# Moving the issue of 168 copies from SyncE to ScalarE in an eight-core transformer and state-space kernel

## The chip, the cores and the metric

The kernel runs on 8 cores of one Trainium2 chip. Each core works on its own two sequences of a batch of 16, with all weights, and no core waits for another. The time is that of the slowest core, in microseconds (us) on the device. Each core has TensorE (PE), VectorE (DVE), ScalarE (ACT), GpSimd (POOL) and SyncE (SP), five instruction streams that meet only by semaphores, and DMA engines that carry out the copies which the streams issue.

## The reference

Input: 16 sequences of 256 tokens, 128 wide, float32. In order: a residual 16-head latent attention; a stack of six layers, each windowed attention (16 heads of 64, window 32) and a gated feed-forward part; a state-space layer (a Mamba-2 kind of block); a stack of two layers of windowed attention (8 heads, window 64) and feed-forward; each of the four behind a normalisation and with a residual. One layer of the six-layer stack, cut to what matters:

```python
qkv = shift_tokens(x) @ Wqkv                     # 128 -> 3 * 16 * 64
q, k = l2norm(q) * qs, l2norm(k) * ksc           # per head
q, k = rotary(q, scale), rotary(k, 1 / scale)
# windows of 32 tokens; each looks at itself and at the window before it
bk2, bv2 = look(bk), look(bv)                    # 64 keys, 64 values per window
attn = softmax(mask(q @ bk2.T * 8))
x = x + (attn @ bv2) @ Wo
x = x + (a * gelu(gate)) @ W2 + b2               # a, gate = LN(shift_tokens(x)) @ W1 + b1
```

The values `bv2` of a window are 64 rows: the 32 tokens of the window before and its own 32.

## The kernel before, in words

A core's 512 tokens are four tiles of 128 tokens; a sequence is a block of two tiles, an even one and an odd one. The six-layer stage `lb` walks over 12 blocks (6 layers x 2 sequences), that is 24 tiles `u`. Each engine executes its own written-out order, a string of steps in the table `ORDER`; a step such as `v1.0'` is a letter (the kind), the tile in the block, a part, and as many primes as blocks that it lags behind. Thus work of several blocks is interleaved, and nothing is decided at run time: an engine waits at the head of its stream until the semaphores that its step names have come.

Steps that the change and the prediction touch:

- `Q` (`project`, L1435) on TensorE: one 512-column part of the Q, K and V projection into one of two PSUM banks `proj`. It waits until the part two before it has been taken out of its bank.
- `q` (`squares`, L776) on ScalarE: squares of a Q or K part, for its norm. `r` (`rotate`, L1092 to L1099) on VectorE sums the squares and makes the two rotary products; then the bank of that part is free. GpSimd adds the products (L638), makes the inverse norms and multiplies by them (L651).
- `R` (`turn_qk`, L1442) on TensorE turns a finished Q or K part into a `turn` bank, of which there are two; `r` (`qk_store`) on ScalarE, copying through the helper at L674, empties it.
- `v` (`v_store`, L787) on ScalarE copies a V part from its bank into `v_tile[u % 2]`, with tokens on partitions; two such steps make a tile (`v0.0`, `v0.1` of the even tile, `v1.0'`, `v1.1'` of the odd one), each adds 1 to `v_stored`.
- `build_windows` (L512 to L521): TensorE's value product needs the 64 value rows of a window on one half of the partitions, and three of four windows of a tile lie elsewhere. So copies by DMA bring them from `v_tile` into `v_win[u % 2]`: six for an even tile, eight for an odd one, whose first window also reads the last 32 rows of the even tile. All add to `v_windows[u % 2]`.
- `V` (`values_32`, L1496) on TensorE multiplies the turned probabilities by `v_tile` and `v_win`; it waits for `v_windows`. The V store of the next tile waits for it too, before it overwrites `v_tile`.
- `O` (`turn_o`, L1545) and `o` (`oT_store`, L674) turn the attention's output through the same `turn` banks; `W` (`wo_tile`, into `acc`) is the output projection, behind which the residual, the layer norm and the feed-forward part of the block hang.

SyncE issues all DMAs of the kernel: constants, the weights of two layers ahead of time, and in the six-layer stage, tile by tile, first the copies of `build_windows(u)` and then one piece of the weights of the next layer (for the fourth tile of a layer: the rotary rows, `wo`, `w1`, `w2` in two pieces, and the vectors). What ScalarE has behind the V stores is set by its order, `v0.1 o1.0' z0.7'' q1.0 z0.8'' o1.1'` and `v1.1' q0.0 r1.0' q0.1 r1.1'` (the `z` steps belong to the state-space layer and are there in the last blocks alone).

Of the kernel before, what the change touches and what calls it, by code (L numbers as in the profile page):

```python
# [12 lines left out]
P = 128  # L13
# [3 lines left out]
HD = 64  # L17
PAD = 64
BLK = 64
QB = 32  # L20
# [211 lines left out]
def windows(sems, u):  # L232
    return sems[u % 2], (u // 2 + 1) * 16 * (6 + 2 * (u % 2))
# [17 lines left out]
def build(nc, a, out):  # L251
    ctx = ExitStack()
    with ctx:
        def sb(name, shape, dt=F32):
            return ctx.enter_context(nc.sbuf_tensor(name, shape, dt))
# [96 lines left out]
        v_tile = [sb(f"v_tile{i}", [P, 16, HD + 1]) for i in range(2)]  # L352
        v_win = [sb(f"v_win{i}", [P, 3, 8, HD + 1]) for i in range(2)]
# [84 lines left out]
        @block.sync  # L438
        def _(sp):
            x_dram = a["x"].rearrange("b (u p) d -> p (b u) d", p=P)  # L440
            sp.dma_start(xin[:], x_dram).then_inc(s.x_in, 16)
            for dst, src in ((ident, "c_ident"), (upper, "c_upper"), (strict, "c_strict"), (headmask, "c_headmask")):
                sp.dma_start(dst[:], a[src]).then_inc(s.c_in, 16)
            for dst, src in ((a_wl, A["Wl"]), (a_wq, A["Wq"]), (a_wk, A["Wk"]), (a_wv, A["Wv"]), (a_b, a["a_cols"])):
                sp.dma_start(dst[:], src).then_inc(s.a_in, 16)
            sp.dma_start(a_bv[:], a["L0_attn_bv"].rearrange("(o n) -> o n", o=1).to_broadcast([P, P])).then_inc(s.a_in, 16)
            sp.dma_start(a_wo[:], A["Wo"]).then_inc(s.a_in, 16)
            for dst, src in ((m_win, "m_win"), (m_cw, "m_cw"), (m_nw, "m_nw"), (m_init, "m_init")):
                sp.dma_start(dst[:], a[src]).then_inc(s.m_in, 16)
            sp.dma_start(m_wout[:], a["m_wout"].rearrange("(c p) n -> p c n", p=P)).then_inc(s.m_in, 16)  # L450
            sp.dma_start(m_rows[:], a["m_rows"].rearrange("(o r) h -> o r h", o=1).to_broadcast([P, 3, M_HEADS])).then_inc(s.m_in, 16)
            def layers(c, consts, before=None):

                if before is not None:
                    sp.wait_ge(before.tables, before.LAYERS)
                sp.dma_start(rot[:], c.rot).then_inc(consts, 16)
                sp.dma_start(maskf[:], c.mask).then_inc(consts, 16)
                inner = c.H * HD


                def load_rows(L):
                    sp.dma_start(rows[:], c.rows[L].rearrange("(o n) -> o n", o=1).to_broadcast([P, 4 * HD])).then_inc(c.w_rows, 16)

                def load_qkv(L, part):
                    lo, hi = part * inner, (part + 1) * inner
                    sp.dma_start(wqkv[:, L % 2, lo:hi], c.wqkv[L, :, lo:hi]).then_inc(c.w_qkv[L % 2], 16)

                def load_o(L):
                    sp.dma_start(wo[:, L % 2, 0:c.H // 2, :], c.wo[L].rearrange("(c p) n -> p c n", p=P)).then_inc(c.w_o[L % 2], 16)

                def load_ff(L):
                    sp.dma_start(w1[:, L % 2], c.w1[L]).then_inc(c.w_ff[L % 2], 16)
                    sp.dma_start(w2[:, L % 2, 0:2, :], c.w2[L, 0:2 * P, :].rearrange("(c p) n -> p c n", p=P)).then_inc(c.w_ff[L % 2], 16)
                    sp.dma_start(w2[0:FS[2], L % 2, 2, :], c.w2[L, 2 * P:HID, :]).then_inc(c.w_ff[L % 2], 16)

                def load_vec(L):
                    sp.dma_start(vec[:, L % 2], c.vec[L]).then_inc(c.w_ff[L % 2], 16)


                def load_first(L):  # L480
                    if before is not None:
                        past = before.LAYERS - B + 1 + L
                        sp.wait_ge(before.proj_full, past * T * before.J)
                        sp.wait_ge(s.m_ssr, TS)
                    for part in range(3):
                        load_qkv(L, part)
                    if before is not None:
                        sp.wait_ge(before.wo_full, past * T)
                    load_o(L)
                    if before is not None:  # L490
                        sp.wait_ge(before.w2_full, past * B)
                    load_ff(L)
                    if before is not None:
                        sp.wait_ge(before.xi_ready, past * B)
                    load_vec(L)


                def load_piece(L, i):
                    if i < 3:
                        if i == 0:  # L500
                            sp.wait_ge(c.proj_full, (L - 1) * T * c.J)
                        load_qkv(L, i)
                        return
                    sp.wait_ge(c.wo_full, (L - 1) * T)
                    load_o(L)
                    sp.wait_ge(c.w2_full, (L - 1) * B)
                    load_ff(L)
                    sp.wait_ge(c.xi_ready, (L - 1) * B)
                    load_vec(L)


                def build_windows(u):  # L512
                    i = u % 2
                    sp.wait_ge(c.v_stored, (u + 1) * c.NQ)
                    for r in range(2):
                        heads, top = slice(8 * r, 8 * r + 8), HD * r
                        sp.dma_start(v_win[i][top:top + HD, 1], v_tile[i][QB:3 * QB, heads]).then_inc(c.v_windows[i], 16)
                        sp.dma_start(v_win[i][top:top + HD, 2], v_tile[i][HD - top:P - top, heads]).then_inc(c.v_windows[i], 16)
                        sp.dma_start(v_win[i][top + QB:top + HD, 0], v_tile[i][0:QB, heads]).then_inc(c.v_windows[i], 16)
                        if i == 1:  # L520
                            sp.dma_start(v_win[1][top:top + QB, 0], v_tile[0][P - QB:P, heads]).then_inc(c.v_windows[i], 16)  # L521

                load_rows(0)
                load_first(0)
                if c.LAYERS > 1:
                    sp.wait_ge(c.tables, 1)
                    load_rows(1)
                    load_first(1)
                if c.W == QB:
                    for u in range(c.N * TS):  # L530
                        build_windows(u)
                        if u % T == 3 and 2 <= u // T + 2 < c.LAYERS:
                            sp.wait_ge(c.tables, u // T + 2)
                            load_rows(u // T + 2)
                        if 2 <= u // T + 1 < c.LAYERS:
                            load_piece(u // T + 1, u % T)

            layers(lb, s.lb_c)

            layers(ld, s.ld_c, lb)  # L540

            o_dram = out.rearrange("b (u p) d -> p (b u) d", p=P)
            sp.wait_ge(s.fin_st, 1)
            sp.dma_start(o_dram, out_sb[:]).then_inc(s.out_done, 16)
            sp.wait_ge(s.out_done, 16)
# [124 lines left out]
        def _(act):  # L670
            link = Chain(act, s.act_step)

            def copy(out_, in_):
                return act.activation(out_, in_, ACT.Copy)  # L674
# [83 lines left out]
            def layers(c, before):  # L758
# [17 lines left out]
                    act.activation(sq[k % 2], proj[(u * c.J + j) % 2][:], ACT.Square).then_inc(c.sq_ready, 1)  # L776


                def v_store(u, t, j):
                    act.wait_ge(c.proj_full, u * c.J + QK + j + 1)  # L780
                    if u >= 2:
                        act.wait_ge(c.o_full, (u - 1) * c.G)
                        if c.W == QB:
                            act.wait_ge(*windows(c.v_windows, u - 1))
                    heads, src = slice(8 * j, 8 * j + 8), proj[(u * c.J + QK + j) % 2][:].rearrange("p (h d) -> p h d", d=HD)
                    if c.W == QB:
                        copy(v_tile[t % 2][:].rearrange("p (r q h) d -> p q r h d", r=2, q=2)[:, j, :, :, 0:HD],  # L787
                             src.rearrange("p (r h) d -> p r h d", r=2)).then_inc(c.v_stored, 1)
                        return
                    if u == 0:  # L790
                        act.wait_ge(s.ones_set, 6)
                    copy(v_tile[t % 2][:, heads, 0:HD], src)
                    rows_ = slice(0, BLK) if t % 2 else slice(P - c.W, P)
                    copy(v_edge[t // 2][rows_, heads, 0:HD], src[rows_]).then_inc(c.v_stored, 1)
# [73 lines left out]
            act.wait_ge(s.zeroed, 3)  # L868
            act.wait_ge(s.ones_set, 4)
            layers(lb, (1, 1))  # L870


# [851 lines left out]
```

## Time and profile before

| what | value |
|---|---|
| median of 3 runs | 761.8 us (758.13 to 763.48) |
| profiled execution | 762.19 us |
| its span on the slowest core (core 7) | 760.2 us |
| spans of the eight cores | 746.7 to 760.2 us |
| TensorE busy | 646.1 us (85%) |
| VectorE busy | 508.0 us (67%) |
| GpSimd busy | 412.8 us (54%) |
| ScalarE busy | 409.4 us (54%) |
| copies `v_win <- v_tile`, all on SyncE's queue | 96 of 130 KB and 72 of 65 KB, median 2.4 and 2.1 us to landing |
| mean busy share of the core's DMA engines by queue 1 | 19.2% |

The span is the time from the first to the last instruction on that core; what the execution has beyond it (2.0 us) lies around the program. Busy times are of instructions that compute: issuing a DMA is not counted, so an engine that issues one does not look busy in this table. The granted clock is the share of TensorE's full 2.4 GHz that the chip gave it; 0.50 is 1.2 GHz.

### The profile page before, as it was taken

The page shows a single profiled execution, that of the slowest core. Times are in us where ns is not written, and L with a number is a line of the kernel's source. Part 1 is how long each engine was busy: PE and PEld are TensorE (multiplying, and loading weights), DVE is VectorE, ACT ScalarE, POOL GpSimd, SP SyncE. Part 2 cuts the span into 40 slices and gives each one's busy share as a digit, 9 for nine tenths or more (in the row PEclk, how much of TensorE's full clock was granted, in tenths as well). Part 3 has the DMA queues.
Part 4 walks back from the last instruction along what each step waited for, and adds up shares of the span by engine and source line. Part 5 has one row for each costly group of instructions (what it writes and reads, how often), then busy time and mean ns, then how long its engine had stood idle before and what let it go on. Part 6 is the DMA issues. An engine that isn't in the chain of part 4 may idle for free.

```text
span 760.2 us, 24403 instructions; the slowest of 8 cores (746.7 to 760.2 us)
## 1 busy us (share of the span) xinstructions
PE 646.1 (85%) x10010; PEld 448.8 (59%) x10010; DVE 508.0 (67%) x1084; ACT 409.4 (54%) x743; POOL 412.8 (54%) x756
## 2 busy tenths in 40 slices
PE   3898568999898999978999998989988576999984
PEld 1676425666665666655666666566676454666663
DVE  2555547787867787857785877786665565675742
ACT  1546125575646575646564756564762443576652
POOL 3000158777766677756775776775611436557520
PEclk9699868999999999999999999999997597999997
DMA  6300051112221522141314131311102300000000
GB/s 124 116 3 2 4 178 34 49 44 73 70 67 31 141 51 86 51 121 30 108 50 123 43 95 36 101 46 37 52 23 81 93 1 1 1 2 1 1 2 14
DMA packets 32301, 41.52 MB, mean 55 GB/s; under 512 B 5912, under 2 KB 19264, under 8 KB 32192
## 3 DMA queue, kind: packets, MB, share of 16 engines
q1 hardware_dynamic: 32192, 39.97, 19.2%
q8 instruction: 80, 1.31, 0.7%
q14 instruction: 29, 0.24, 0.1%
HBM read 22.12 MB, written 0.26 MB: 29 GB/s over the span
## 4 chain that ended last, share of the span: by engine, by line
PE 66%; DVE 13%; ACT 6%; POOL 6%; issue 6%; DMA 1%; SPq 1%; POOLq 0%; DVEq 0%; ACTq 0%
PE proj L1207 20%; PE acc L1207 11%; PE sc L1207 10%; PE ops L1207 6%; PE turn L1207 5%; PE turn L1442 4%; PE turn L1545 3%; PE turn L1492 2%; DVE ssq L1092 2%; PE turn L1257 2%; DVE rcs L1099 2%; DVE rcs L1098 1%; POOL rcs L651 1%; PE acc L1211 1%; ACT oT L674 1%
## 5 line engine op out<-in xcount | busy, mean ns | idle before, releaser
L1207 PE MATMUL proj<-wqkv,hT 128*128 128x512 f32 x336 | 186.1, 645 | 9.1 <-DVE rcs L1099 7.6
L638 POOL TENSOR_TENSOR rcs<-rcs 128x512 f32<-128x512 f32 x112 | 142.1, 1273 | 85.5 <-DVE rcs L1099 84.4
L651 POOL TENSOR_TENSOR rcs<-rcs,inv 128x512 f32<-128x512 f32 x112 | 115.4, 1053 | 1.6
L1092 DVE TENSOR_REDUCE ssq<-region 128x8 f32<-128x512 f32 x112 | 75.8, 677 | 42.5 <-PE turn L1442 23.7
L776 ACT ACTIVATE region<-proj 128x512 f32<-128x512 f32 x112 | 66.9, 598 | 48.3 <-PE proj L1207 48.0
L1098 DVE TENSOR_TENSOR rcs<-proj,rots 128x512 f32<-128x512 f32 x112 | 76.2, 680 | 0.0
L1099 DVE TENSOR_TENSOR rcs<-proj,rots 128x512 f32<-128x512 f32 x112 | 76.2, 680 | 0.0
L1442 PEld LDWEIGHTS turn<-ident,rcs 128*128 128x128 f32 x448 | 52.9, 144 | 36.9 <-issue 18.2
L1442 PE MATMUL turn<-ident,rcs 128*128 128x128 f32 x448 | 67.3, 282 | 8.6 <-POOL rcs L651 8.6
L1207 PEld LDWEIGHTS proj<-wqkv,hT 128*128 128x128 f32 x336 | 55.4, 199 | 30.3 <-DVE rcs L1099 16.2
L674 ACT ACTIVATE oT<-turn 128x512 f32<-128x512 f32 x72 | 43.2, 600 | 52.2 <-PE turn L1545 51.3
L1207 PE MATMUL sc<-kT,region 64*32 64x64 f32 (+2 forms) x3392 | 54.6, 226 | 11.1 <-issue 11.1
L1207 PEld LDWEIGHTS acc<-oT,wo 128*128 128x128 f32 x448 | 54.3, 196 | 13.2 <-ACT oT L674 11.6
L1207 PEld LDWEIGHTS sc<-kT,region 64*32 64x32 f32 (+1 forms) x3392 | 50.0, 107 | 18.9 <-issue 17.5
L1207 PE MATMUL acc<-oT,wo 128*128 128x128 f32 x448 | 58.3, 284 | 2.0 <-ACT oT L674 1.5
L1207 PE MATMUL turn<-xnT,w 128*128 128x256 f32 (+1 forms) x192 | 53.2, 419 | 6.5 <-DVE region L1174 5.3
L563 POOL TENSOR_SCALAR rstd<-ln_mv 128x2 f32<-128x2 f32 (+1 forms) x6 | 1.2, 193 | 96.4 <-DVE ln_mv L890 84.0
L1207 PE MATMUL ops<-v_tile,pbuf 64*32 64x65 f32 (+1 forms) x576 | 48.2, 227 | 3.3 <-issue 3.1
L1207 PE MATMUL ops<-v_win,pbuf 64*32 64x65 f32 (+1 forms) x1216 | 46.8, 226 | 4.4 <-ACT pbuf L674 3.1
L1207 PEld LDWEIGHTS ops<-v_win,pbuf 64*32 64x32 f32 (+1 forms) x1216 | 37.2, 108 | 22.6 <-issue 14.3
L809 ACT ACTIVATE pbuf<-pbuf 128x512 f32<-128x512 f32 x64 | 38.8, 627 | 17.9 <-DVE pbuf L1112 11.4
L1207 PEld LDWEIGHTS turn<-xnT,w 128*128 128x128 f32 (+1 forms) x192 | 34.6, 193 | 19.5 <-issue 13.4
(272 smaller groups left out, 1363.4 us busy)
## 6 DMA issues: line engine op xcount, KB each, us to landing
v_win<-v_tile SPq DMA_DIRECT2D x96, 130.0 KB, 2.4
wqkv<-in_L0f_wqkv SPq DMA_DIRECT2D x18, 512.0 KB, 4.3
v_win<-v_tile SPq DMA_DIRECT2D x72, 65.0 KB, 2.1
wo<-in_L0f_wo SPq DMA_DIRECT2D x6, 512.0 KB, 7.8
w<-in_L0f_w SPq DMA_DIRECT2D x6, 341.0 KB
wqkv<-in_L1f_wqkv SPq DMA_DIRECT2D x6, 256.0 KB, 4.3
rows<-in_lb_rows SPq DMA_DIRECT2D x6, 128.0 KB, 5.7
w<-in_L0f_w SPq DMA_DIRECT2D x6, 128.0 KB
```

The lines of the kernel that those rows point to most:

```text
L638: pool.tensor_tensor(rc[k % 4], rc[k % 4], rs[k % 4], ALU.add).then_inc(c.summed, 1)
L651: pool.tensor_tensor(v, v, f, ALU.mult).then_inc(c.roped, 1)
L674: return act.activation(out_, in_, ACT.Copy)
L776: act.activation(sq[k % 2], proj[(u * c.J + j) % 2][:], ACT.Square).then_inc(c.sq_ready, 1)
L809: act.activation(p, p, ACT.Exp).then_inc(c.p_ready, 1)
L1092: dve.tensor_reduce(ssq[:, u % 2, 8 * j:8 * j + 8], sq[k % 2].rearrange("p (h d) -> p h d", d=HD), AX_X, ALU.add).then_inc(c.sum_ready, 1)
L1098: dve.tensor_tensor(rc[k % 4].rearrange("p (h r d) -> p h r d", r=2, d=HD // 2), q, tab[0], ALU.mult)
L1099: dve.tensor_tensor(rs[k % 4].rearrange("p (h r d) -> p h r d", r=2, d=HD // 2), q[:, :, ::-1, :], tab[1], ALU.mult).then_inc(c.rotated, 1)
L1207: return pe.matmul(o, l, r, start=start, stop=stop, skip_group_check=True)
L1257: last = pe.transpose(turn[n % 2][:, i * P:(i + 1) * P], prob[n % NP_][:, i * P:(i + 1) * P], ident[:])
L1442: last = pe.transpose(turn[j % 2][:, i * P:(i + 1) * P], rc[(u * QK + j) % 4][:, i * P:(i + 1) * P], ident[:])
L1545: last = pe.transpose(turn[i % 2][:, r * P:(r + 1) * P], o_tok[t % 2][:, (4 * i + r) * P:(4 * i + r + 1) * P], ident[:])
```

## The change

The function `build_windows` moves from SyncE's stream to ScalarE's: the same six or eight DMAs, with the same addresses and the same semaphores, are issued by ScalarE, at the end of the step that stores the second V part of a tile, after a wait until both V stores have been written. SyncE keeps the wait for `v_stored` in its loop and issues only weights and constants. Nothing else differs.

```diff
@@ SyncE
-                def build_windows(u):
-                    i = u % 2
-                    sp.wait_ge(c.v_stored, (u + 1) * c.NQ)
-                    for r in range(2):
-                        heads, top = slice(8 * r, 8 * r + 8), HD * r
-                        sp.dma_start(v_win[i][top:top + HD, 1], v_tile[i][QB:3 * QB, heads]).then_inc(c.v_windows[i], 16)
...
                     for u in range(c.N * TS):
-                        build_windows(u)
+                        sp.wait_ge(c.v_stored, (u + 1) * c.NQ)
                         if u % T == 3 and 2 <= u // T + 2 < c.LAYERS:
@@ ScalarE
+                def build_windows(u):
+                    i = u % 2
+                    act.wait_ge(c.v_stored, (u + 1) * c.NQ)
+                    for r in range(2):
+                        heads, top = slice(8 * r, 8 * r + 8), HD * r
+                        act.dma_start(v_win[i][top:top + HD, 1], v_tile[i][QB:3 * QB, heads]).then_inc(c.v_windows[i], 16)
+                        act.dma_start(v_win[i][top:top + HD, 2], v_tile[i][HD - top:P - top, heads]).then_inc(c.v_windows[i], 16)
+                        act.dma_start(v_win[i][top + QB:top + HD, 0], v_tile[i][0:QB, heads]).then_inc(c.v_windows[i], 16)
+                        if i == 1:
+                            act.dma_start(v_win[1][top:top + QB, 0], v_tile[0][P - QB:P, heads]).then_inc(c.v_windows[i], 16)
...
                 def v_store(u, t, j):
...
                              src.rearrange("p (r h) d -> p r h d", r=2)).then_inc(c.v_stored, 1)
+                        if j == c.NQ - 1:
+                            build_windows(u)
                         return
```

ScalarE's stream around the second V store of an even tile, before (`v_tile0` is the even tile's, `oT` an O store, `region<-proj` a square):

```order
L674 ACTIVATE v_tile0<-proj0 128x2x4x64
L674 ACTIVATE v_tile0<-proj1 128x2x4x64
L674 ACTIVATE oT<-turn0 128x4x128
L776 ACTIVATE region<-proj0 128x512
L674 ACTIVATE oT<-turn1 128x4x128
```

and with the change (line numbers shift with the moved function):

```order
L663 ACTIVATE v_tile0<-proj0 128x2x4x64
L663 ACTIVATE v_tile0<-proj1 128x2x4x64
L773 DMA v_win0<-v_tile0 64x520
L774 DMA v_win0<-v_tile0 64x520
L775 DMA v_win0<-v_tile0 32x520
L773 DMA v_win0<-v_tile0 64x520
L774 DMA v_win0<-v_tile0 64x520
L775 DMA v_win0<-v_tile0 32x520
L663 ACTIVATE oT<-turn0 128x4x128
L765 ACTIVATE region<-proj0 128x512
L663 ACTIVATE oT<-turn1 128x4x128
```

Six issues stand between the V store and the O store. For an odd tile there are eight, ahead of a square and a Q store (`region<-turn`):

```order
L663 ACTIVATE v_tile<-proj 128x2x4x64
L773 DMA v_win<-v_tile 64x520
L774 DMA v_win<-v_tile 64x520
L775 DMA v_win<-v_tile 32x520
L777 DMA v_win<-v_tile 32x520
L773 DMA v_win<-v_tile 64x520
L774 DMA v_win<-v_tile 64x520
L775 DMA v_win<-v_tile 32x520
L777 DMA v_win<-v_tile 32x520
L765 ACTIVATE region<-proj 128x512
L663 ACTIVATE region<-turn 128x4x128
```

On SyncE the same copies are gone, and its weight loads follow one another with only waits between.

## Rows read from the trace of the kernel before

**Rows 1.** Windows: span, busy (count) of PE, PEld, DVE, ACT, POOL; PEclk, DMA.

```profile
280.00:316.00 36.00, 34.65 (x709) 24.07 (x709) 28.77 (x63) 23.36 (x42) 27.43 (x47) 1.00 0.27 75
316.00:352.00 36.00, 29.70 (x563) 20.24 (x549) 24.43 (x52) 17.34 (x30) 22.14 (x43) 0.95 0.33 84
```

**Rows 2.** Timeline, ACT around two V stores: start, us, instruction, idle before.

```profile
256.02 0.60 ACT L674 ACTIVATE v_tile<-proj 128x512 f32<-128x512 f32 x1 [1.03 <-PE proj L1207]
257.39 0.60 ACT L674 ACTIVATE oT<-turn 128x512 f32<-128x512 f32 x1 [0.78 <-PE turn L1545]
...
258.75 0.59 ACT L674 ACTIVATE oT<-turn 128x512 f32<-128x512 f32 x1
```

**Rows 3.** Timeline, ACT around the next tile's second V store.

```profile
277.53 0.59 ACT L674 ACTIVATE v_tile<-proj 128x512 f32<-128x512 f32 x1
278.46 0.60 ACT L776 ACTIVATE region<-proj 128x512 f32<-128x512 f32 x1 [0.34 <-PE proj L1207]
278.95 0.59 ACT L674 ACTIVATE region<-turn 128x512 f32<-128x512 f32 x1
...
280.25 0.59 ACT L674 ACTIVATE kT<-turn 128x512 f32<-128x512 f32 x1
```

**Rows 4.** Timeline, SP's queue: a run of six copies, one of eight.

```profile
256.64 0.50 SPq L517 DMA_DIRECT2D v_win<-v_tile  x1
...
259.68 0.58 SPq L519 DMA_DIRECT2D v_win<-v_tile  x1
...
278.14 0.48 SPq L517 DMA_DIRECT2D v_win<-v_tile  x1
...
282.41 0.57 SPq L521 DMA_DIRECT2D v_win<-v_tile  x1
283.03 0.57 SPq L466 DMA_DIRECT2D wqkv<-in_L0f_wqkv  x1
...
319.57 0.57 SPq L462 DMA_DIRECT2D rows<-in_lb_rows  x1
...
324.31 0.37 SPq L477 DMA_DIRECT2D vec<-in_lb_vec  x1
```

**Rows 5.** All instructions on tile v_win: ns min/median/max; landing.

```profile
L518 SPq DMA_DIRECT2D v_win<-v_tile x48: 482/582/1434, 109.7 to 546.7; - x48
...
DMA to landing us min/median/max: 2.0/2.4/4.2
```

**Rows 6.** Timeline, PE, same block.

```profile
258.67 0.66 PE L1442 MATMUL turn<-ident,rcs 128*128 128x128 f32 x4
259.39 2.05 PE L1207 MATMUL acc<-oT,wo 128*128 128x128 f32 x16
```

**Rows 7.** Timeline, PE, next tile.

```profile
280.88 1.09 PE L1442 MATMUL turn<-ident,rcs 128*128 128x128 f32 x8
281.81 1.02 PE L1207 MATMUL proj<-wqkv,hT 128*128 128x512 f32 x2
```

**Rows 8.** Timeline, DVE, same stretch.

```profile
279.09 0.69 DVE L1092 TENSOR_REDUCE ssq<-region 128x8 f32<-128x512 f32 x1 [0.56 <-ACT region L776]
...
280.29 0.68 DVE L1099 TENSOR_TENSOR rcs<-proj,rots 128x512 f32<-128x512 f32 x1
...
285.67 0.68 DVE L1122 TENSOR_REDUCE nmax<-sc 128x8 f32<-128x512 f32 x1
```

**Rows 9.** Timeline, PE: an idle stretch in another block.

```profile
329.85 0.21 PE L1207 MATMUL ops<-v_tile,pbuf 64*32 64x65 f32 x1 [3.09 <-issue]
```

**Rows 10.** Windows of 1 us around it, columns as in Rows 1.

```profile
330.00:331.00 1.00, 1.00 (x12) 0.51 (x4) 0.69 (x3) 0.00 (x0) 1.00 (x2) 0.50 0.00 0
...
333.00:334.00 1.00, 1.00 (x31) 0.83 (x17) 0.57 (x3) 0.00 (x0) 1.00 (x2) 0.80 0.01 2
```

**Rows 11.** Timeline, DVE behind the very first run of copies.

```profile
113.99 0.69 DVE L1092 TENSOR_REDUCE ssq<-region 128x8 f32<-128x512 f32 x1 [6.65 <-PE turn L1442]
```

**Rows 12.** Tile v_win on PE, 283 to 292: first and last start.

```profile
L1207 PE MATMUL ops<-v_win,pbuf x24: 213/217/242, 290.2 to 290.9; 64*32 64x65 f32 x24
```

More of the change, by code:

```diff
@@ L509, in load_piece @@
                     load_vec(L)
-                def build_windows(u):
-                    i = u % 2
-                    sp.wait_ge(c.v_stored, (u + 1) * c.NQ)
-                    for r in range(2):
-                        heads, top = slice(8 * r, 8 * r + 8), HD * r
-                        sp.dma_start(v_win[i][top:top + HD, 1], v_tile[i][QB:3 * QB, heads]).then_inc(c.v_windows[i], 16)
[L518 to L521, printed above, removed]
                 load_rows(0)
```

## The prediction

> **What bounds the kernel now.** I read the windows by stage first, then the timelines of ACT, SP, PE and DVE in one block of the six-layer stage, because all 24 runs of copies lie in that stage. The profiled execution took 762.2 us, 0.4 above the median of the three runs (761.8); the sum below is made against 762.2 and the 0.4 taken off at the end. A 36 us window of that stage, about one block of two tiles, shows TensorE busy for 34.65 us and ScalarE for 23.36 [rows 1]. So TensorE has next to no slack, and ScalarE has some 12 us of idle time in a block; the reader is to see that the second number says nothing yet, since it matters where that idle time lies.
>
> It does not lie behind the V stores. After the second V store of an even tile ScalarE is free at 256.02 + 0.60 = 256.62, and the steps behind it are the two O stores at 257.39 and 258.75, on which TensorE depends [rows 2]. After the second V store of an odd tile it is free at 278.12, and a square follows at 278.46 and a Q store at 278.95 [rows 3]. Both are places where ScalarE feeds the other engines.
>
> On SyncE the copies cost queue time, not only transfer time. Six issues run from 256.64 to 260.26, 3.62 us, and eight from 278.14 to 282.98, 4.84 us [rows 4]: the median issue takes 0.58 us and 0.04 passes to the next [rows 5]. They begin 0.02 us after the store ends, so SyncE is not late for them. Today this delays nobody: the first value product that reads the eight copies starts at 290.2 [rows 12], while the last was issued by 282.98 and a landing takes 4.2 us at most [rows 5], that is by 287.2.
>
> **Removed.** 168 issues leave SyncE (12 x 6 + 12 x 8). That gains nothing: nothing waits on SyncE there, and the weight load behind them at 283.03 [rows 4] moves up to about 278.2, earlier than anyone needs it. The wait for the V store stays on SyncE, so the loads keep their pace.
>
> **Added on ScalarE, price of an issue.** No ScalarE issue is in this trace. The nearest rows are SyncE's issues of the very same copies, 0.58 us. From below it could be 0, if ScalarE handed an issue on and went straight to its next step; from above, one issue in each run as long as the slowest of their second kind, 1.434 us [rows 5], adds 0.85 us to every run. I take 0.58 us, the same instruction with the same descriptors, and that the engine's next step waits for it. The profiled span of such an issue is what the Trainium skill, page Perfetto Trace Analysis, section on the lifecycle of an HWDGE DMA instruction, says it is: the sequencer is free for its next instruction only when the descriptors have been generated. Against that stands a sentence of the page DMA: Bandwidth & Descriptors, section Issuing engines are not separate DMA queues, by which the time to initiate a DMA is usually small relative to the DMA itself; by it the sum would be near 762. Here 0.58 stands against a landing of 2.4 us [rows 5], a quarter, and the six or eight come in a row.
>
> **Even tiles (six copies).** ScalarE is held from 256.64 to 260.30. The first O store then starts at 260.30 instead of 257.39, and with ScalarE's spacing of 0.49 us a step [rows 3] the square at 260.79 and the second O store at 261.28, ending at 261.87 instead of 259.34. TensorE's Q transposition at 258.67 needs the bank that the first O store empties, so it moves to about 260.95, and the output projection at 259.39 needs the second O store [rows 6]: it moves to 261.9. That is 2.5 us of delay, with TensorE idle nearly throughout. The residual, the layer norm and the feed-forward part all hang on that projection, so nothing catches up.
>
> **Odd tiles (eight copies).** ScalarE is held from 278.14 to 283.02. The square starts 4.56 us late, the Q store at 283.5, the K store (row at 280.25 [rows 3]) at 284.5. TensorE's third group of transpositions (280.88) needs the bank that the Q store empties at 284.1, the fourth the one of the K store, at 285.1; the next projection (281.81 [rows 7]) follows at about 285.65, 3.85 us late. VectorE starts its reduction (279.09) 4.56 us late and runs without a gap to the softmax maximum at 285.67 [rows 8], so the probabilities come 4.2 to 4.5 us late. So the delay is about 4.2 us by VectorE's path, 3.85 by TensorE's.
>
> **TensorE's clock.** These holes are new, and a hole has an afterprice. In another block TensorE sat idle for 3.09 us [rows 9]; right behind it the granted clock was 0.50, the 1.2 GHz level, for three windows of 1 us with TensorE busy throughout, then 0.80 for one [rows 10]. That is 3 x 0.5 + 0.2 = 1.7 us of full-speed work lost. The holes here are of the same size (2.3 us or more on even tiles, 3.2 on odd ones), so I add 1.7 to each: even tiles 2.5 + 1.7 = 4.2 us; odd tiles 3.85 + 1.7 = 5.5 on TensorE's path, which then hides VectorE's 4.2.
>
> **Sum.** The very first run of six is covered: VectorE waited 6.65 us there for a transposition that comes out of GpSimd's chain [rows 11], longer than the run. That leaves 11 x 4.2 + 12 x 5.5 = 46.2 + 66 = 112 us. 762.2 + 112 - 0.4 = **874 us**, nearly 15% slower. Two terms stay outside: long issues (up to 23 x 0.85 = 20 us more), and instruction-issue gaps of TensorE like the one in rows 9, which a new hole could swallow (some us less).
>
> **Rivals.**
> 1. ScalarE's issues are free or fit its idle time. 12 us idle against 8.5 us of issues in a block speaks for it, the places of the V stores against it. If an issue costs below about 0.04 us, the 0.34 us that the square waits anyway [rows 3] covers all eight, and the time is 762: not slower. Above that each 0.1 us of an issue costs 0.8 us per odd tile. Chance 0.10, with 762 to 790 us.
> 2. The clock stays up. Then even tiles cost 2.5 and odd ones 4.2: 762 + 27.5 + 50.4 = 840. For it: a hole split by short transpositions may not count as idle. Chance 0.17, 825 to 855.
> 3. The two queues get into each other's way. SyncE's loads now issue at the same moment as ScalarE's copies: one of 0.57 us behind three tiles of a layer, and six from 319.57 to 324.68, 5.1 us, behind the fourth [rows 4]. If ScalarE waited for all of these, four layers with loads give 4 x (1.7 + 5.1) = 27 us more: 901, and with long issues 921. The mechanism has a page behind it: Perfetto Trace Analysis, the same section, has a sequencer wait for a lock on a shared descriptor generator. No row of this trace has two issuers at once. Chance 0.12, 895 to 925.
> 4. The copies land late and the values wait. The slack is 290.2 - 287.2 = 3.0 us at worst, and copies and value products both move by about the same; worth 0 to 1 us, inside the forecast.
> 5. Part of each delay is absorbed that I hold to be exposed (790 to 825). TensorE's 34.65 of 36 speaks against it. Chance 0.06.
>
> The forecast itself has 0.55, with 855 to 895 us as its own range. The range that should hold 8 in 10 takes in rivals 2 and the lower half of 3: **825 to 910**. A difference of about 1% is what runs of this kernel can tell from none. Faster 0.02 (nothing here can gain, but for an unforeseen effect of emptier SyncE), same 0.08 from rival 1, slower 0.90.
>
> **What the profile after would show.** Issues on ScalarE's queue of about 0.58 us, and an O store about 3.7 us behind the even V store, a square about 4.9 us behind the odd one; if these stand directly behind the V store, rival 1 holds. Idle stretches of TensorE of 2 to 3.5 us ahead of a Q transposition, released by ScalarE, twice a block, with granted clock 0.9 or less over a block instead of 1.00; at 1.00, rival 2. Issues longer than 0.58 exactly where SyncE issues too are rival 3. A block should be about 9.7 us longer. The prediction is wrong in its base if an issue on ScalarE is not priced like SyncE's.

## The result

The changed kernel takes 871.2 us (865.6 to 876.27), the kernel before 761.0 beside it: a ratio of 1.1469, 95% interval 1.1415 to 1.1522. That is 110 us slower, against a forecast of 874 and a range of 825 to 910. The profiled execution took 874.62 us, with a span of 872.6 on the slowest core. A kernel's time here is the median of its executions, without those few in which the cores of one die showed a lower clock and took some per cent longer.

First the page of the profile after: busy time, share of the span and instructions of each engine, and then the shares of the chain that ended last.

```profile
PE 685.1 (79%) x10010; PEld 476.8 (55%) x10010; DVE 508.9 (58%) x1084; ACT 407.5 (47%) x743; POOL 412.1 (47%) x756
...
PE 52%; ACTq 12%; DVE 12%; ACT 10%; issue 7%; POOL 6%; DMA 1%; SPq 1%; POOLq 0%; DVEq 0%
```

ScalarE's compute is unchanged (407.5 us against 409.4 before), but ScalarE's queue, `ACTq`, now holds 12% of the chain that set the end, 105 us; before it had 0%. (`ACTq` is the queue in which ScalarE issues DMAs; "issue" is time for which the profile shows no wait.) TensorE's busy time has grown from 646.1 to 685.1 us with the same 10010 matmuls: the same work went slower.

### The profile page after: what moved, and what is told of

It is laid out like the page before. It is cut to its first block, busy times and chain, and to the rows that moved or that the text cites. A ratio compares the mean times of both kernels' runs of the same rounds, so it can differ in the third digit from the quotient of the medians.

```text
span 872.6 us, 24415 instructions; the slowest of 8 cores (857.3 to 872.6 us)
## 1 busy us (share of the span) xinstructions
PE 685.1 (79%) x10010; PEld 476.8 (55%) x10010; DVE 508.9 (58%) x1084; ACT 407.5 (47%) x743; POOL 412.1 (47%) x756
## 4 chain that ended last, share of the span: by engine, by line
PE 52%; ACTq 12%; DVE 12%; ACT 10%; issue 7%; POOL 6%; DMA 1%; SPq 1%; POOLq 0%; DVEq 0%
PE proj L1210 15%; PE acc L1210 10%; PE sc L1210 8%; PE turn L1445 4%; ACTq L775 4%; ACTq L774 4%; PE turn L1210 3%; PE ops L1210 3%; ACTq L773 3%; ACTq L777 2%; PE turn L1548 2%; PE turn L1260 2%; ACT pbuf L663 2%; ACT v_tile L663 1%; DVE ssq L1095 1%
## 5 line engine op out<-in xcount | busy, mean ns | idle before, releaser
L1210 PE MATMUL proj<-wqkv,hT 128*128 128x512 f32 x336 | 192.6, 665 | 10.5 <-DVE rcs L1102 8.2
L1445 PE MATMUL turn<-ident,rcs 128*128 128x128 f32 x448 | 81.3, 321 | 88.1 <-ACT region L663 49.5
L1445 PEld LDWEIGHTS turn<-ident,rcs 128*128 128x128 f32 x448 | 61.2, 164 | 121.6 <-issue 89.7
L1210 PEld LDWEIGHTS proj<-wqkv,hT 128*128 128x128 f32 x336 | 57.8, 208 | 30.8 <-DVE rcs L1102 15.7
L1210 PEld LDWEIGHTS acc<-oT,wo 128*128 128x128 f32 x448 | 64.4, 228 | 12.0 <-ACT oT L663 11.9
L1210 PE MATMUL acc<-oT,wo 128*128 128x128 f32 x448 | 69.4, 319 | 1.8 <-ACT oT L663 1.8
L1210 PE MATMUL sc<-kT,region 64*32 64x64 f32 (+2 forms) x3392 | 56.4, 234 | 8.2 <-issue 8.2
L1210 PE MATMUL turn<-xnT,w 128*128 128x256 f32 (+1 forms) x192 | 51.2, 406 | 6.8 <-DVE region L1177 6.0
L1548 PEld LDWEIGHTS turn<-ident,o_tok 128*128 128x128 f32 x224 | 28.9, 154 | 30.0 <-DVE o_tok L1144 16.5
```

Of the source, the lines that this page charges most:

```text
L1210: return pe.matmul(o, l, r, start=start, stop=stop, skip_group_check=True)
L1445: last = pe.transpose(turn[j % 2][:, i * P:(i + 1) * P], rc[(u * QK + j) % 4][:, i * P:(i + 1) * P], ident[:])
L1548: last = pe.transpose(turn[i % 2][:, r * P:(r + 1) * P], o_tok[t % 2][:, (4 * i + r) * P:(4 * i + r + 1) * P], ident[:])
```

## The profile after, place by place

ScalarE's timeline around the second V store of an even tile (start, us, instruction, idle before it); it answers to [rows 2] and, for the issues, to [rows 4]:

```profile
295.70 0.60 ACT L663 ACTIVATE v_tile<-proj 128x512 f32<-128x512 f32 x1 [1.02 <-PE proj L1210]
296.33 0.51 ACTq L773 DMA_DIRECT2D v_win<-v_tile  x1
...
299.43 0.60 ACTq L775 DMA_DIRECT2D v_win<-v_tile  x1
300.14 0.60 ACT L663 ACTIVATE oT<-turn 128x512 f32<-128x512 f32 x1 [3.84 <-issue]
...
301.11 0.61 ACT L663 ACTIVATE oT<-turn 128x512 f32<-128x512 f32 x1
```

The V store ends at 296.30, the six issues fill the time from 296.33 to 300.03, and the first O store begins at 300.14, 3.84 us behind the V store where it was 0.77 before. The same for an odd tile, against [rows 3]:

```profile
320.34 0.59 ACT L663 ACTIVATE v_tile<-proj 128x512 f32<-128x512 f32 x1
320.96 0.49 ACTq L773 DMA_DIRECT2D v_win<-v_tile  x1
...
325.34 0.60 ACTq L777 DMA_DIRECT2D v_win<-v_tile  x1
326.04 0.60 ACT L765 ACTIVATE region<-proj 128x512 f32<-128x512 f32 x1 [5.10 <-issue]
326.53 0.59 ACT L663 ACTIVATE region<-turn 128x512 f32<-128x512 f32 x1
```

The square starts 5.11 us behind the end of the V store (320.93), before it was 0.34. The profile names nothing that the square waited for ("issue"): it is the sequencer itself that was occupied. All issues on the tile, ns least, median and most, and the landing of the copies in us, against [rows 5]:

```profile
L773 ACTq DMA_DIRECT2D v_win<-v_tile x48: 493/574/1203, 110.5 to 650.6; - x48
L774 ACTq DMA_DIRECT2D v_win<-v_tile x48: 594/605/1537, 111.1 to 651.2; - x48
L775 ACTq DMA_DIRECT2D v_win<-v_tile x48: 539/602/2061, 111.7 to 651.9; - x48
L777 ACTq DMA_DIRECT2D v_win<-v_tile x24: 597/600/1447, 131.5 to 652.5; - x24
...
DMA to landing us min/median/max: 2.0/4.5/7.7
```

The median issue takes 0.60 us on ScalarE where SyncE's took 0.58. Of the 168, 15 took over 0.9 us, up to 2.1; on SyncE before, 14 did, up to 2.5. The Trainium skill, page Perfetto Trace Analysis, section on the HWDGE instruction's lifecycle, has the sequencer free for its next instruction only when the descriptors are generated; these rows agree. What TensorE then waits for in the stage (total us, times, longest), from 136 to 640 us:

```profile
PE turn L1445 <- ACT region L663: 46.1, 11, 4.9
PE turn L1445 <- ACT oT L663: 29.2, 10, 3.5
PE sc L1210 <- issue: 8.2, 7, 1.5
...
PE turn L1445 <- POOL rcs L640: 2.5, 1, 2.5
```

These transpositions wait at the two holes of a block: ahead of the third group of an odd tile (the bank that the Q store empties), 4.2 us on average, and ahead of the first of an even tile (the bank that the O store empties), 2.9 us. Before, the stage had no such wait. TensorE's timeline at the even one and, after it, at the odd one that follows, against [rows 6] and [rows 7]:

```profile
300.88 1.08 PE L1445 MATMUL turn<-ident,rcs 128*128 128x128 f32 x4 [2.48 <-POOL rcs L640]
301.77 3.05 PE L1210 MATMUL acc<-oT,wo 128*128 128x128 f32 x16
```

```profile
327.27 0.63 PE L1445 MATMUL turn<-ident,rcs 128*128 128x128 f32 x4 [3.56 <-ACT region L663]
328.25 1.08 PE L1445 MATMUL turn<-ident,rcs 128*128 128x128 f32 x4 [0.35 <-ACT kT L663]
329.12 1.91 PE L1210 MATMUL proj<-wqkv,hT 128*128 128x512 f32 x2
```

This even hole is the one in which the profile names GpSimd: its product of the same Q part ended at 300.78, 0.04 us behind the O store (300.74). In the other ten it names the O store.

The output projection behind the even hole takes 3.05 us instead of 2.05, and the projection behind the odd one 1.91 instead of 1.02. The windows say why (span, busy time and count of PE, PEld, DVE, ACT and POOL, then granted clock, DMA share and GB/s): first the whole stage, then 1 us each from the end of the even hole on. (The DMA share counts packets by their start and can pass 1.)

```profile
136.00:636.00 500.00, 400.87 (x7060) 277.05 (x7060) 303.20 (x650) 240.54 (x425) 280.78 (x491) 0.91 0.23 55
300.00:301.00 1.00, 0.12 (x1) 0.15 (x2) 0.00 (x0) 0.86 (x2) 1.00 (x2) 0.74 1.07 141
301.00:302.00 1.00, 1.00 (x5) 0.80 (x6) 0.00 (x0) 0.71 (x2) 0.78 (x1) 0.50 1.03 216
302.00:303.00 1.00, 1.00 (x6) 1.00 (x6) 0.92 (x2) 0.00 (x0) 0.00 (x0) 0.50 0.81 177
303.00:304.00 1.00, 1.00 (x7) 1.00 (x7) 0.96 (x2) 0.00 (x0) 0.00 (x0) 0.55 0.13 27
```

Behind a hole of 2.48 us the granted clock falls to 0.50, the 1.2 GHz level, just as TensorE has work again; so it did in [rows 10]. The slowness goes with the clock and not with the DMA traffic beside it: from 302 to 304 the DMA share falls from 0.81 to 0.13, and the projection still runs at 6 and 7 matmuls a us. In the next block, behind a hole of 2.98 us, the clock stayed at 1.00, and the same projection ran at 12 a us and took 2.05 us:

```profile
347.10 2.05 PE L1210 MATMUL acc<-oT,wo 128*128 128x128 f32 x16 [0.26 <-ACT oT L663]
```

```profile
348.00:349.00 1.00, 1.00 (x12) 1.00 (x11) 0.84 (x2) 0.00 (x0) 0.07 (x1) 1.00 0.03 12
```

Over the stage the clock is 0.91, where before it was 0.98:

```profile
136.00:520.00 384.00, 354.00 (x6730) 243.99 (x6731) 291.01 (x619) 231.31 (x404) 270.97 (x475) 0.98 0.26 70
```

## The experiments

Each is the changed kernel or the kernel before with one edit; 760.5 to 760.7 us is the kernel before on the same chips.

### The wait alone

```diff
 # copies on SyncE as before
                         if j == c.NQ - 1:
-                            build_windows(u)
+                            act.wait_ge(c.v_stored, (u + 1) * c.NQ)
```

> SyncE issues all copies as before; ScalarE has only the wait for its own V stores at the place where the changed kernel issues them. Theory (the issues hold ScalarE): the wait itself is worth some 0.1 us at 24 places, so 761 to 764 us. Rival (the wait for the store to end, which drains ScalarE, is a good part of the loss): 780 us or more.

Measured: 758.0 us, ratio 0.9986 (0.9956 to 1.0016). The wait for its own store costs ScalarE nothing that can be seen, so the loss lies in the issues.

### ScalarE held by computing

```diff
 # copies on SyncE as before
                         if j == c.NQ - 1:
-                            build_windows(u)
+                            act.wait_ge(c.v_stored, (u + 1) * c.NQ)
+                            for _ in range(7 if t % 2 == 0 else 10):
+                                link(copy(held[:], upper[:]))
```

> SyncE issues all copies as before; ScalarE has the wait and then 7 (even tile) or 10 (odd tile) chained copies of a constant into an unused tile, meant to hold it for about 4.0 and 5.7 us, as the six and eight issues do in the changed kernel. No DMA leaves ScalarE. Theory (it is the holding, not the queue): 871 us, 855 to 890. Rival (two issuing queues disturb each other, or copies that land in 4.5 us instead of 2.4 make the values late): 761 to 770.

`held` is a new tile that nothing reads. Measured: 861.5 us, ratio 1.1337 (1.1291 to 1.1384): 101 of the 110 us of loss are there with no DMA on ScalarE. ScalarE's timeline at an odd tile, and the landing of SyncE's copies:

```profile
307.81 0.59 ACT L675 ACTIVATE v_tile<-proj 128x512 f32<-128x512 f32 x1
308.43 5.52 ACT L675 ACTIVATE held<-upper 128x384 f32<-128x384 f32 x10
313.98 0.60 ACT L777 ACTIVATE region<-proj 128x512 f32<-128x512 f32 x1
```

```profile
DMA to landing us min/median/max: 2.0/2.4/3.5
```

The ten steps hold it for 5.52 us, like eight issues, while the copies land in 2.4 us as before. The holding is the cause; two issuing queues and late copies can account for no more than about the remaining 10 us, and of these some are only a shorter hold (3.85 + 5.52 us a block where the issues' runs average 4.08 + 5.69).

### The loads out of the copies' way

```diff
                         sp.wait_ge(c.v_stored, (u + 1) * c.NQ)
+                        sp.wait_ge(*windows(c.v_windows, u))
```

> The changed kernel, but SyncE also waits until the copies of the tile have landed before it issues the next piece of weights. Theory (held ScalarE): landing goes back from 4.5 to 2.4 us and the time stays, 860 to 873, since nobody waits for the copies; runs of issues lose their long ones at most, 0.3 to 0.7 us each, that is up to 12 us. Rival (the two queues in each other's way are a large part of it): 840 us or less.

Measured: 873.8 us, ratio 1.1494 (1.1437 to 1.1551), and the landing:

```profile
DMA to landing us min/median/max: 2.0/2.4/3.2
```

With the weights sent only after the copies have landed, landing is back at 2.4 us, 3.2 at most, and the time does not move. So slow landings delay nobody. Runs of issues grew shorter by 0.05 and 0.18 us on average (4.08 to 4.03 and 5.69 to 5.51), no more than runs of issues scatter among themselves, and far from what the third rival wanted.

### The clock held up

```diff
+WARM = (5, 7)
...
                 def turn_qk(u, t, j):
+                    if c.W == QB and (t % 2 == 0 and j == 0 or t % 2 == 1 and j == 2):
+                        for _ in range(WARM[t % 2]):
+                            mm(acc[:, 2 * P:4 * P], ident[:], upper[:, 0:2 * P])
                     pe.wait_ge(c.roped, u * QK + j + 1)
```

> The changed kernel, with 5 matmuls of 256 columns (even tile) or 7 (odd tile) into unused columns of a bank, ahead of the transposition at which TensorE stands idle; they do no work of the computation and fill about 2.3 and 3.2 us of the holes. Theory (of 110 us, some 40 are work done at the 1.2 GHz level behind the holes): the granted clock stays near 1.00 through the stage and the time falls by 25 to 40 us, to 831 to 846. Rival (the lower clock is covered by VectorE's path, the holes alone are the price): 865 to 880.

Measured: 841.2 us, ratio 1.1069 (1.1018 to 1.112), 30 us less than the changed kernel with 144 useless matmuls more (each leaves two records in the trace, so seven are `x14`). TensorE's timeline at an odd tile, where the filler stands in the hole, and the stage's window:

```profile
313.23 3.29 PE L1211 MATMUL acc<-upper,ident 128*128 128x256 f32 x14
317.75 0.63 PE L1449 MATMUL turn<-ident,rcs 128*128 128x128 f32 x4 [1.24 <-ACT region L664]
```

```profile
136.00:606.00 470.00, 425.74 (x7302) 297.19 (x7303) 299.57 (x647) 237.88 (x421) 280.36 (x488) 0.99 0.25 58
```

The holes are still there, but mostly no longer idle, and the clock stays at 0.99. In the changed kernel's stage the lower level took 39 us of full-speed work from TensorE while it was busy (summed over half-microsecond windows from 136 to 636); here it takes 3 (136 to 606), and in the kernel before it took 7 (136 to 544). Of these 36 us less, 30 came back in the time; where the rest went is not shown. What is left, 80 us, is the holes themselves; the prediction's sum without the clock was 78.

### Even tiles alone, odd tiles alone

```diff
 # SyncE issues the copies of the other tiles
-                        if j == c.NQ - 1:
+                        if j == c.NQ - 1 and u % 2 == 0:      # the other run: == 1
                             build_windows(u)
```

> Only the even tiles' copies (six issues) are ScalarE's, right behind the V store; the odd tiles' stay on SyncE. Theory by the prediction's terms: 11 x 4.2 = 46 us more than before, 807 (800 to 815). Rival (a covered or much smaller delay at this place): 785 or less.

Measured: 802.9 us, ratio 1.0569 (1.0526 to 1.0612), that is 42 us: 3.8 for each of 11 even tiles.

> Only the odd tiles' copies (eight issues) are ScalarE's; the even tiles' stay on SyncE. Theory by the prediction's terms: 12 x 5.5 = 66 us more than before, 827 (820 to 840). If the two places do not add up, this and the run with even tiles alone miss 110 us together.

Measured: 825.3 us, ratio 1.0862 (1.0808 to 1.0915), that is 65 us: 5.4 for each of 12 odd tiles. Together 107 of 110 us: the two places add up.

### Half of each tile's copies

```diff
 # ScalarE; SyncE issues r = 1
-                    for r in range(2):
+                    for r in (0,):
```

> ScalarE issues one half of each tile's copies (three and four), SyncE the other half. Theory (short holes are partly covered and leave the clock up): 11 x 0.7 + 12 x 1.8 = 29 us more than before, 790 (780 to 800). Rival (a price for each issue, in proportion): half of 110, 816.

Measured: 800.7 us, ratio 1.0543 (1.0503 to 1.0583), that is 40 us, between the two expectations. The issues on the tile show what the expectation missed:

```profile
L518 SPq DMA_DIRECT2D v_win<-v_tile x24: 595/598/1414, 108.0 to 578.7; - x24
L785 ACTq DMA_DIRECT2D v_win<-v_tile x24: 549/852/1457, 108.1 to 578.7; - x24
```

Here the two queues issue at the same moment, and the second copy takes ScalarE 0.85 us instead of 0.60. Runs of three averaged 2.26 us and runs of four 3.05; the expectation's 0.7 and 1.8 us go with runs of about 1.78 and 2.46. If the difference is passed on whole, 0.48 x 11 + 0.59 x 12 = 12 us more, 29 becomes 41. The clock stayed at 0.97 over the stage, as the theory had it. So a price in proportion to the number of issues is wrong. Two queues that issue at once do lengthen ScalarE's issues, while SyncE's second goes from 0.58 to 0.60 only. In the changed kernel 39 of the 168 issues overlap one of SyncE's, and their median is 0.605 us against 0.602 for the others; of the 15 long ones only 4 overlap one.

### The same six issues in another place

```diff
-  z0.6'' v0.1 o1.0' z0.7'' q1.0 z0.8'' o1.1' z0.9'' z0.10'' x0.0' ...
+  z0.6'' v0.1 o1.0' z0.7'' q1.0 z0.8'' o1.1' w0.0 w0.1 w0.2 w0.3 z0.9'' z0.10'' x0.0' ...
 # w0.4 ahead of q1.3, w0.5' behind g0.1'': each step w issues one copy of the even tile
```

> As the run with even tiles alone, but ScalarE issues those six copies where it stood idle before: four behind the second O store, one ahead of the last square of the tile, one behind the second GELU. Theory (the place is the price): 761 to 772. Rival (any issue on ScalarE costs what it costs, wherever it stands; or two issuing queues cost): 795 to 810.

Measured: 759.6 us, ratio 0.9993 (0.9966 to 1.002). ScalarE's timeline behind the second O store:

```profile
258.12 0.60 ACT L676 ACTIVATE oT<-turn 128x512 f32<-128x512 f32 x1
258.13 2.97 ACTq L789 DMA_DIRECT2D v_win<-v_tile  x4
261.32 0.41 ACT L676 ACTIVATE fT<-x 64x255 f32<-64x255 f32 x1 [2.60 <-DVE x L1161]
```

The four issues run from 258.13 to 261.10, beside the O store and then in the 2.60 us for which ScalarE waits for VectorE anyway, as it did in the kernel before:

```profile
261.94 0.41 ACT L674 ACTIVATE fT<-x 64x255 f32<-64x255 f32 x1 [2.60 <-DVE x L1148]
```

The same 72 issues on the same engine cost 42 us behind the V store and nothing here. None of the runs is faster, clear of noise, than the kernel before, on whose SyncE the issues cost nothing.

## Why the prediction came out as it did

- **Price of an issue.** Taken as SyncE's 0.58 us and as blocking: measured 0.60, blocking. The other end of that bound, zero, and with it the first rival, is excluded. The Trainium skill, page DMA: Bandwidth & Descriptors, section Issuing engines are not separate DMA queues, has the time to initiate a DMA usually small relative to the DMA itself. That does not carry here: 0.6 us stands against a landing of 2.4, and 168 of them stand in a compute engine's stream.
- **The place.** Shown by the run with the six issues moved: idle time of ScalarE is worth something only where the issues stand.
- **Even and odd tiles.** 4.2 and 5.5 us were forecast for each, 3.8 and 5.4 measured in the runs apart. The path was as told: O store and R transposition on one side, Q store and third group on the other; the odd holes were longer than the 3.5 us told, up to 4.9. The very first run of six was covered as told: VectorE waited 6.65 us there before and after.
- **The clock.** The mechanism was right, and its size nearly. Without it the prediction had 840 us (its second rival), so it was worth 34 of the 112 us; the run with the clock held up took 841, so 30. Each of the 21 drops cost 39 / 21 = 1.9 us of work, where 1.7 was put in.
- **Left outside the sum.** Long issues were set aside, but they came: runs average 4.08 and 5.69 us where the sum had 3.62 and 4.84, that is 0.46 x 11 + 0.85 x 12 = 15 us too little. This was the mis-sized term, and the trace before had it: SyncE's runs averaged 4.04 and 5.46 us there, and the two runs of [rows 4], from which the sum took its lengths, are the shortest of their kind. Nor is 1.434 us the longest issue:

```profile
L519 SPq DMA_DIRECT2D v_win<-v_tile x48: 568/579/2450, 110.4 to 547.3; - x48
L521 SPq DMA_DIRECT2D v_win<-v_tile x24: 571/577/1723, 130.2 to 547.9; - x24
```

  Against the 15 us stand the 4 us too much for the clock, and instruction-issue gaps of TensorE, of which the holes may have swallowed some: from 136 us to the end of the stage 11.4 + 3.1 us before, 8.2 in the first of these rows after, 6 us less.

```profile
PE sc L1207 <- issue: 11.4, 7, 2.0
...
PE ops L1207 <- issue: 3.1, 1, 3.1
```

  112 + 15 - 4 - 6 = 117; where the other 7 us to the measured 110 went stays open. The prediction read TensorE's slack from a full block (34.65 of 36 us), while over the stage TensorE was busy for 354 of 384, so it had more room than told. That 112 and 110 lie closer than the terms is luck in part.
- **Landing.** "4.2 us at most" did not hold: the median went from 2.4 to 4.5 us and the longest to 7.7. Nobody waited for it, as the run with the loads later shows.
- **The third rival** (two queues in each other's way, up to 27 us) exists, as the run with halves shows, but its effect in the changed kernel is at most small: the issues' runs are 0.05 to 0.2 us longer than with the loads out of the way, and the time is the same.
- **The block's length.** 9.7 us more were forecast; runs of six begin every 46.7 us on average ((623.71 - 110.48) / 11) where it was 37.6, 9.0 more.

## What to carry to other kernels

Count a DMA issue as an instruction in the stream of the engine that issues it (0.6 us for the copies here), which no busy share shows, and look at what stands behind it in that stream rather than at the engine's idle total. SyncE, which had nothing else to do, issued for nothing; on ScalarE the issues were free only inside waits that were there anyway. The holes in TensorE's work were paid twice, 80 us as idle time and 30 as slower work behind them, so add both when a change opens one. Take the length of a run of issues from the mean of all runs, not from one.

## What was not expected of the hardware

The copies' landing depends on what the other queue sends at the time. By layers of the changed kernel, first the layer that runs beside no large weight loads, then one beside them:

```profile
DMA to landing us min/median/max: 2.0/2.4/3.9
```

```profile
DMA to landing us min/median/max: 4.0/5.0/7.5
```

In the kernel before, where each tile's weights were issued behind its copies on the same queue, it was 2.4 us [rows 5], and with the loads sent later it was 2.4 again. And nearly every one of the 22 holes from 136 to 636 us was followed by a drop of the clock, 21 drops in all, though the holes differ in length (2.39 to 4.87 us). The one without a drop is the hole of 2.98 us shown above, longer than several that had one.
